# Two attention layers, a spiking feed-forward and a mixture of experts: the mask addition moved to the end of GpSimd's step, another feed-forward buffering, four result buffers

### Which function is being tuned?

```python
# layer 0 attention: 16 heads of 64, one shared key/value head, one null key
q = l2norm(q) * q_scale;  k = l2norm(k) * k_scale
sim = jnp.einsum('bhid,bjd->bhij', q, k) * SCALE + attn_bias   # relative positions, causal
sim = jnp.where(m, sim, neg)                                   # mask of the keys
out = jnp.einsum('bhij,bjd->bhid', softmax(sim), v)
return ln(out @ Wout, g_out)

# layer 0 feed-forward: x + mean of 5 spike steps
h = jnp.square(jax.nn.relu(x @ W_fc.T));  y = h @ W_proj.T
for _ in range(5):
    reset = (mem - 1 > 0);  mem = 0.9 * mem + y - reset;  spikes += (mem - 1 > 0)

# layer 1: attention without the l2 norms, then a block of 4-head attention and
# a mixture of 8 experts, top 2, beside a shared expert
h = silu(x @ W1.T) * (x @ W3.T);  eo = h @ W2.T
```

### What does the change do?

Three parts. (1) In each step of both attention layers POOL adds the mask to the bias after everything else instead of before the layer norm's power; the order within the other engines stays. (2) In the feed-forward `cT` is doubled and copied at f = 5 instead of f = 7; the hidden part uses two PSUM banks instead of four, and the product y alternates between `psQ` and `psS`, so that `fire` reads y from PSUM where it read `cur` from SBUF. (3) The experts' results and their row indices have four buffers instead of two. The regions of SBUF for the new buffers are declared accordingly.

```diff
@@ POOL, attention step
-                    t = i - 1
-                    if live(t):
-                        if isinstance(t, int) and t == 0:
-                            causal(L)
-                            pool.wait_ge(sem("l_mask"), nth(L, "mask", 1))
-                        reach(pool, sem("t_m0"), done + t)
-                        nc.gpsimd.tensor_tensor(masked[:], bias_t[:], negmask[:, bass.ds(t, 1), :].to_broadcast([P, H, S]),
-                                                ALU.add).then_inc(sem("t_bm"), 1)
                     t = i + 2
                     if live(t):
                         pool.wait_ge(sem("t_mv"), done + t + 1)
...
                         nc.gpsimd.tensor_tensor(by_head, by_head, rq[par][:].unsqueeze(2).to_broadcast([P, H, DH]),
                                                 ALU.mult).then_inc(sem("t_qs"), 1)
 
+                    t = i - 1
+                    if live(t):
+                        if isinstance(t, int) and t == 0:
+                            causal(L)
+                            pool.wait_ge(sem("l_mask"), nth(L, "mask", 1))
+                        reach(pool, sem("t_m0"), done + t)
+                        nc.gpsimd.tensor_tensor(masked[:], bias_t[:], negmask[:, bass.ds(t, 1), :].to_broadcast([P, H, S]),
+                                                ALU.add).then_inc(sem("t_bm"), 1)
@@ feed-forward, buffers
-        cT = [sb("ffn_work", f"cT{i}", [P, KD, GT], F32R) for i in range(2)]
+        region("second_cT", 8 * K, at=attw + 2 * 4 * KD * (INNER + KVN) + 4 * CH * D)
+        cT = [[sb(where, f"cT{i}{j}", [P, KD, GT], F32R) for j in range(2)] for i, where in enumerate(("ffn_work", "second_cT"))]
-        up_bank = (psQ[:, 0, :], psQ[:, 1, :], psW[:], psM[:])
+        up_bank = (psW[:], psM[:])
+        y_bank = (psQ, psS)
@@ ACT, feed-forward
-                    if f == FC - 1 and not last:
-                        act.wait_ge(sem("f_up"), FC * g + FC)
-                        ffn_in_hi(g + 1)
+                    if f == 5 and not last:
+                        ffn_in_hi(g + 1, 1 - par)
@@ DVE, the spike steps
-                    ins = nc.vector.scalar_tensor_tensor(step[:], cur[:], LIF_BETA, cur[:], ALU.mult, ALU.add)
+                    ins = nc.vector.scalar_tensor_tensor(wide(step), wide(cur), LIF_BETA, y, ALU.mult, ALU.add)
...
-                    ins = nc.vector.scalar_tensor_tensor(step[:], minus[:], LIF_BETA, cur[:], ALU.mult, ALU.subtract)
+                    ins = nc.vector.scalar_tensor_tensor(wide(step), wide(minus), LIF_BETA, y, ALU.mult, ALU.subtract)
@@ TensorE, feed-forward
-                reach(pe, sem("f_relu"), s - 3)
+                reach(pe, sem("f_relu"), s - 1)
...
                 if f == 0:
-                    reach(pe, sem("f_y"), g)
+                    reach(pe, sem("f_lif"), FIRES * (g - 1))
@@ experts, results
-        result = [sb("tile", f"result{i}", [P, D], F32) for i in range(2)]
+        region("result", 4 * K, at=place["bias"][0] - 4 * K)
+        result = [sb("result", f"result{i}", [P, D], F32) for i in range(4)]
-        idx = [sb("tile", f"idx{i}", [P, 1], I32) for i in range(2)]
+        idx = [sb("tile", f"idx{i}", [P, 1], I32) for i in range(4)]
```

More of the change, by code:

```diff
@@ L137, in loaded, with stored @@
     return 4 * (r - m) + 16
-def stored(r, par):
-    return 8 * (r - par)
+def stored(r, m):
+    return 4 * (r - m)
 def build(nc, a, out):
@@ L567, in _ @@
                 load_expert(p, p + 1, sem("e_last"))
-            for par in range(2):
-                sp.wait_ge(sem(f"e_stored{par}"), 16 * ROUTED // 2)
+            for m in range(4):
+                sp.wait_ge(sem(f"e_stored{m}"), 16 * ROUTED // 4)
             for g in range(GROUPS):
@@ L614, in causal @@
                 pool.wait_ge(sem("l_braw"), nth(L, "braw", 48))
-                pool.wait_ge(sem("t_rstd"), L["done"] + 3)
+                pool.wait_ge(sem("t_rstd"), L["done"] + 4)
                 if L["cosine"]:
                     pool.wait_ge(sem("t_rk"), 2)
-                    pool.wait_ge(sem("t_rq"), 1)
+                    pool.wait_ge(sem("t_qs"), 2)
                 else:
@@ L761, in fetch, with store_result @@
                                              in_offset=bass.IndirectOffsetOnAxis(ap=src[m][:], axis=0)).then_inc(sem(f"e_rows{m}"), 16)
-            def store_result(r, par):
+            def store_result(r, m):
                 apart(pool, (sem("e_idx"), r + 1),
                             (sem("e_out"), FIRST + r + 1))
-                nc.gpsimd.indirect_dma_start(out=results, out_offset=bass.IndirectOffsetOnAxis(ap=idx[par][:], axis=0),
-                                             in_=result[par][:], in_offset=None, bounds_check=SEQS * S * TOP_K - 1,
-                                             oob_is_err=False).then_inc(sem(f"e_stored{par}"), 16)
+                nc.gpsimd.indirect_dma_start(out=results, out_offset=bass.IndirectOffsetOnAxis(ap=idx[m][:], axis=0),
+                                             in_=result[m][:], in_offset=None, bounds_check=SEQS * S * TOP_K - 1,
+                                             oob_is_err=False).then_inc(sem(f"e_stored{m}"), 16)
             pool.wait_ge(sem("r_hot"), 1)
@@ L779, in _ @@
                 for m in range(4):
-                    store_result(4 * quad + m, m % 2)
+                    store_result(4 * quad + m, m)
                     fetch(4 * quad + m + 8, m)
             for r in range(ROUTED - 8, ROUTED):
-                store_result(r, r % 2)
+                store_result(r, r % 4)
             for g in range(len(SUM_STEP)):
@@ L903, in _, with ffn_in_hi @@
             attention(LAYERS[0], second_layer)
-            def ffn_in_hi(g):
+            def ffn_in_hi(g, par):
                 act.wait_ge(sem("f_cTp"), g + 1)
-                nc.scalar.activation(cT[0][:], psT[:], ACT.Copy).then_inc(sem("f_chi"), 1)
+                reach(act, sem("f_up"), FC * (g - 1))
+                nc.scalar.activation(cT[par][0][:], psT[:], ACT.Copy).then_inc(sem("f_chi"), 1)
             def ffn_relu(s, f):
@@ L910, in ffn_relu @@
                 reach(act, sem("f_lo"), s - 1)
-                nc.scalar.activation(hf[f % 2][:], up_bank[f % 4], ACT.Relu).then_inc(sem("f_relu"), 1)
+                nc.scalar.activation(hf[f % 2][:], up_bank[f % 2], ACT.Relu).then_inc(sem("f_relu"), 1)
             def ffn_hi(s, par):
@@ L919, in ffn_hi, with ffn_out, ffn @@
                 nc.scalar.activation(hT[par][0][:], hf[par][:], ACT.Copy).then_inc(sem("f_hi"), 1)
-            def ffn_out(g):
+            def ffn_out(g, par):
                 act.wait_ge(sem("f_dn"), FC * g + FC)
-                reach(act, sem("f_lif"), FIRES * g)
-                nc.scalar.activation(cur[:].rearrange("p (a n) -> p a n", a=2), psS[:], ACT.Copy).then_inc(sem("f_y"), 1)
-            def ffn(g, first=False, last=False):
+                reach(act, sem("f_lif"), FIRES * (g - 1) + 2)
+                nc.scalar.activation(cur[:].rearrange("p (a n) -> p a n", a=2), y_bank[par][:], ACT.Copy).then_inc(sem("f_y"), 1)
+            def ffn(g, par, first=False, last=False):
                 for f in range(FC):
-                    if f == FC - 1 and not last:
-                        act.wait_ge(sem("f_up"), FC * g + FC)
-                        ffn_in_hi(g + 1)
+                    if f == 5 and not last:
+                        ffn_in_hi(g + 1, 1 - par)
                     ffn_relu(FC * g + f, f)
@@ L933, in ffn @@
                     if f == 0 and not first:
-                        ffn_out(g - 1)
+                        ffn_out(g - 1, 1 - par)
                     if last and f == 2:
@@ L940, in ffn @@
                         split_out_hi()
[L942 to L948, removed]
+            ffn_in_hi(0, 0)
+            ffn(0, 0, first=True)
+            ffn(1, 1)
+            with act.Fori(1, GROUPS // 2 - 1) as pair:
+                ffn(2 * pair, 0)
+                ffn(2 * pair + 1, 1)
+            ffn(GROUPS - 2, 0)
+            ffn(GROUPS - 1, 1, last=True)
+            ffn_out(GROUPS - 1, 1)
             def block_weights(i):
@@ L1042, in expert_step @@
                     act.wait_ge(sem("e_dn"), t + 1)
-                    reach(act, sem(f"e_stored{par}"), stored(t - FIRST, par))
-                    nc.scalar.activation(result[par][:], psW[:, 0:D], ACT.Copy).then_inc(sem("e_out"), 1)
+                    reach(act, sem(f"e_stored{m}"), stored(t - FIRST, m))
+                    nc.scalar.activation(result[m][:], psW[:, 0:D], ACT.Copy).then_inc(sem("e_out"), 1)
                 t = i - 3
@@ L1305, in ffn_normalise, with ffn_in_lo @@
                 ins.then_inc(sem("f_c0"), 1)
-            def ffn_in_lo(g):
+            def ffn_in_lo(g, par):
                 dve.wait_ge(sem("f_chi"), g + 1)
-                nc.vector.tensor_tensor(cT[1][:], psT[:], cT[0][:].bitcast(F32), ALU.subtract).then_inc(sem("f_clo"), 1)
```

(67 more changed lines are left out.)

### What did one profiled run look like?

One profiled execution on the slowest core, in us unless ns is written; L12 is line 12 of the kernel. 1 busy time (PEld: TensorE's weight loads), 2 busy tenths in 40 slices (PEclk: granted clock), 3 DMA queues, 4 the chain that ended last, 5 costly groups with the idle time before them and its releaser, 6 DMA issues.

```text
span 1675.9 us, 40104 instructions
## 1 busy us (share of the span) xinstructions
PE 1389.0 (83%) x13102; PEld 1158.8 (69%) x13103; DVE 1270.9 (76%) x2457; ACT 911.7 (54%) x1960; POOL 925.2 (55%) x900
## 2 busy tenths in 40 slices
PE   2688888888859898858999999976899449999994
PEld 1566766767648777756777877865788437888883
DVE  4599999999845989998777777765887498444457
ACT  1466666666626555543565555544787326444444
POOL 1678888788726454433433443435887212777723
PEclk9799999999989899878999999998999569999997
DMA  6300000000021000000000000001000502222345
GB/s 185 80 8 5 5 5 5 6 5 5 5 46 31 0 0 0 0 3 23 7 6 5 6 6 5 6 6 45 15 14 15 161 22 80 96 96 95 93 150 173
DMA packets 89521, 63.63 MB, mean 38 GB/s; under 512 B 50798, under 2 KB 84337, under 8 KB 89458
## 3 DMA queue, kind: packets, MB, share of 16 engines
q1 hardware_dynamic: 82546, 44.98, 9.7%
q0 software_dynamic: 6912, 17.84, 3.4%
HBM read 39.18 MB, written 18.35 MB: 34 GB/s over the span
## 4 chain that ended last, share of the span: by engine, by line
PE 36%; DVE 7%; issue 5%; ACT 5%; POOL 2%; DVEq 0%; ACTq 0%; POOLq 0%
PE psQ L1990 8%; PE psW L1741 5%; PE psQ L1698 4%; PE psW L1972 4%; ACT oT L852 2%; PE psS L1713 2%; PE psS L1756 2%; PE psT L1675 1%; PE psM L1964 1%; PE psT L1980 1%; PE psW L1852 1%; PE psW L1904 1%; DVE both L1638 1%; PE psQ L1919 1%; PE psM L1686 1%
## 5 line engine op out<-in xcount | busy, mean ns | idle before, releaser
L639 POOL TENSOR_TENSOR pn<-ex,rden 128x1024 f32<-128x1024 f32 x64 | 122.0, 1906 | 296.9 <-DVE rden L1218 296.9
L1741 PE MATMUL psW<-wout,oT 128*128 128x256 f32 x1536 | 207.7, 289 | 32.8 <-ACT oT L852 19.7
L1741 PEld LDWEIGHTS psW<-wout,oT 128*128 128x128 f32 x1536 | 190.2, 193 | 49.2 <-ACT oT L852 30.1
L1698 PE MATMUL psQ<-wq,xT 128*128 128x512 f32 x768 | 202.6, 416 | 0.0
L1990 PE MATMUL psQ<-W,exT 128*128 (+1 forms) x624 | 172.4, 412 | 0.1
L689 POOL TENSOR_TENSOR hT<-hf,hT 128x512 fp32r<-128x512 f32 x64 | 106.0, 1660 | 118.1 <-ACT hT L919 118.1
L1698 PEld LDWEIGHTS psQ<-wq,xT 128*128 128x128 f32 x768 | 149.4, 202 | 30.0
L846 ACT ACTIVATE ex<-ex 128x1040 f32<-128x1040 f32 x64 | 68.5, 1071 | 138.4 <-DVE ex L1189 138.4
L1168 DVE TENSOR_TENSOR ex<-psS,masked_bias 128x1024 f32<-128x1024 f32 x64 | 78.4, 1224 | 83.9 <-PE psS L1756 67.2
L652 POOL TENSOR_TENSOR masked_bias<-bias_t,negmask 128x1024 f32<-128x1024 f32 x64 | 139.7, 2184 | 0.2
L1990 PEld LDWEIGHTS psQ<-W,exT 128*128 128x128 f32 x624 | 111.1, 192 | 19.1 <-issue 0.4
(11 more groups left out here) (288 smaller groups left out, 3671.7 us busy)
## 6 DMA issues: line engine op xcount, KB each, us to landing
both<-results SPq DMA_DIRECT2D x16, 512.0 KB, 8.4
raw_w<-W SPq DMA_DIRECT2D x27, 256.0 KB, 5.0
vv<-vp SPq DMA_DIRECT2D x256, 16.0 KB, 1.8
xf<-xf_all SPq DMA_DIRECT2D x4, 1024.0 KB
out<-X SPq DMA_DIRECT2D x8, 512.0 KB, 2.9
X<-x SPq DMA_DIRECT2D x1, 3584.0 KB, 16.9
raw_q<-Wq SPq DMA_DIRECT2D x2, 1024.0 KB, 6.6
bvv<-v_all SPq DMA_DIRECT2D x128, 16.0 KB, 1.8
```

The source lines that it names most:

```text
L639: nc.gpsimd.tensor_tensor(pn[:], ex[:, :, 0:S], rden[:].unsqueeze(2).to_broadcast([P, H, S]), ALU.mult).then_inc(sem("t_pn"), 1)
L1698: mm = nc.tensor.matmul(psQ[:, half, :], xT[u][:, k, :], wq[w][:, k, half * 512:half * 512 + 512], start=(k == 0 and j == 0), stop=(k == K ...
L1741: mm = nc.tensor.matmul(psW[:, 0:D], oT[u][:, c, :], wout[w][:, c, :], start=(u == 0 and c == 0 and w == 0), stop=(u == 1 and c == CH - 1))
```

### What were the times without the change?

| | |
|---|---|
| median of 3 runs | 1679.89 us (1679.59 to 1681.35) |
| the profiled execution | 1677.92 us, its span 1675.9 us |
| busy share PE, DVE, ACT, POOL | 83%, 76%, 54%, 55% |
| layer 0 attention, 200 to 300 us: busy PE, DVE, ACT, POOL | 84.96, 95.30, 63.41, 80.54 us, clock 1.00 |
| feed-forward, 650 to 700 us | 44.86, 46.62, 29.67, 26.39 us, clock 0.93 |
| layer 1 attention, 900 to 1000 us | 97.42, 73.14, 57.30, 42.35 us, clock 1.00 |
| experts, 1400 to 1500 us | 96.72, 56.98, 52.96, 66.30 us, clock 1.00 |
| one step of layer 0 (pn to pn, 308.15 to 321.09) | 12.94 us |
| one feed-forward group (611.56 to 642.01) | 30.45 us |

### What did the forecast say?

The prediction took layer 0 to be bound by the recurrence through POOL and DVE, no engine full, and layer 1 and experts by TensorE. 1680 + 20 (layer 0) - 22 (feed-forward) - 1 (rest) = 1677 us, range 1645 to 1694.

### What happened to the run time?

The edit cost 9.7% of the run time.

The changed kernel takes 1844.38 us (median of 8 runs, 1841.76 to 1845.91) against 1680.05 us before in the same comparison: 1.0975 times as long, 95% interval 1.0963 to 1.0987. The forecast was 1677 us.

What follows compares the result with a forecast made beforehand.

Steps and rivals of the forecast that it cites:

- will still wait for the scores: Layer 0 attention: DVE's score addition keeps waiting for the scores, with the subtraction 3.09 us after it.
- The part that was right and did not matter: Layer 0: scaling beats the subtraction, mask comes next, vp stands behind it; 13.7 us a step against 13.0, +20 us.
- small prices: Layer 0: qmx about 0.1 us instead of 1.08, power starting 1.6 us after qss was ready, scaling about 1.77 us alone.
- The feed-forward term: Feed-forward: cT wait of 4.0 us and most DVE stalls go; a group 27.3 us against 30.4, seven groups -22 us.
- Layer 1: Layer 1 and experts: TensorE busy over 96%, so the masks there and the four buffers give about -1 us.
- the feed-forward staying slow: Feed-forward: DVE also remains its limit, only 8 us come back there, and the kernel takes 1692 us.
- the subtraction keeping its turn: Layer 0: the subtraction still goes ahead of the scaling, 1 us gained a step, time near 1630 us.

### Why was the forecast wrong?

**The main cause.** POOL's mask addition for one tile is used by the first instruction of VectorE's next step. Put at the end of POOL's step of layer 0, it stands behind the power for the query norms and the scaling of the queries, and these wait for `qmx`, the 16-column floor under the query norms and the last instruction of VectorE's step. So both engines run in turn: `qmx`, power 2.91 us, scaling 1.90, mask 2.12, then VectorE's 11.2 us from the score addition to the next `qmx`. VectorE waits 7.1 us a step for the mask. It gets 2.5 us back because `qmx` and `vp` (a 64-column subtraction on the values) no longer stand behind POOL, and loses 0.75 to longer waits for ScalarE. So the step grew from 13.0 to 18.4 us and layer 0 by 160.6 us, of 163.6 us in all. With the mask alone put back, the kernel took 1665.5 us; with the mask left at the end but made one tile ahead, 1709.4 us and 13.6 us a step.

**The step that failed.** The forecast said that the score addition "will still wait for the scores" and counted the mask only by what it holds up when it collides. It placed POOL's and VectorE's instructions on one time axis from one `pn` (POOL's normalised probabilities) to the next, with the mask's end at 11.45 us and, before it, the end of VectorE's subtraction at 9.3, which comes behind the score addition. It did not ask which step's mask that addition reads: the one whose end it had drawn at 11.45. The kernel's code shows it: POOL's step i makes the mask for tile i-1, and VectorE's step i+1 begins with the score addition of tile i-1. The wait that the forecast put at nothing measured 7.1 us a step.

**The part that was right and did not matter.** The forecast also said that the scaling would get ahead of VectorE's subtraction, the mask would come next and `vp` would stand behind it, for 13.7 us a step. In the changed kernel none of this happens, since VectorE is idle while POOL works; `vp` takes 0.21 us. With the dependence taken out by making the mask a tile ahead, just this order appears, with a subtraction of 2.50 us, `vp` of 2.08, a step of 13.61 us and layer 0 longer by 17 us, where the forecast had 20. Its small prices were near: in its rows the power began 1.8 us after `qmx` started, where it read 1.6 us after the sum that `qmx` reads; `qmx` alone takes 0.18 us, not 0.1, and the scaling alone 1.90, not 1.77. The Trainium skill has the rule behind it ("SBUF — State Buffer", section "SBUF: two separate sides"): a VectorE instruction with two SBUF inputs and a GpSimd instruction that reads SBUF exclude each other for the whole of an instruction, and whoever starts first has the port. The trace agrees for POOL's 1024-column additions and products, by the 2.50 and 2.08 us above; for POOL's power it does not, since VectorE's small two-input additions beside its 2.91 us kept 0.17 to 0.25 us, and there the measurement decides.

**The feed-forward term.** The forecast gave 27.3 us for a group against 30.4, and -22 us for seven. A group takes 27.85 us, so its price was near. As forecast, the wait for `cT` (the feed-forward's transposed input) went, the spike steps that read y no longer stretch, and two PSUM banks brought new waits. But these new waits, 1.60, 1.47 and 0.58 us, are nearly as long as the 4.01 us that went; 2.3 of the 2.6 us gained are the two products behind the wait, which run at a granted clock of 1.00 and no longer at 0.50 (1.66 and 1.70 us, 2.93 and 2.76 before). The sum was off because two of the seven intervals were not 30.4 us before but 24.3 to 24.5, and one of them grew to 27.0. The whole stretch gave 15.5 us.

**Layer 1.** The forecast said about -1 us for layer 1 and the experts together, since TensorE was busy over 96%. It left out that the mask starts 0.9 us later there (behind the layer norm's power): VectorE then waits for the mask and no longer for the scores, and TensorE's busy time falls from 97 to 93 or 94 us in 100. The step went from 11.37 to 11.86 us, 15.9 us in all. With the mask back the steps are 11.39 us. Everything behind layer 1's attention, where the four result buffers act, gave 2.4 us in this trace, and 1.3 to 3.8 in the others with these buffers; which share the buffers have was not tried.

**The other sides that the forecast named,** the feed-forward staying slow and the subtraction keeping its turn, did not come about; the loss came from a place where the forecast had seen only a small one.

### What carries over to other kernels?

In a software pipeline, before an instruction is moved back in one engine's order, take the index of the tile that it makes and find which step of the other engine reads it first: everything that it now stands behind, and whatever that waits for, is added to that reader's step. If the chain closes on itself (the reader's own last result is what the moved instruction now waits behind), the two engines take turns, and the step becomes the sum of both engines' pieces: here 6.9 us on POOL and 11.2 on VectorE, with the gaps between them 18.4. Making the same thing one tile earlier at the same place takes this dependence out and shows in one run what the place alone costs.

### What was not expected of the hardware?

A very short instruction of VectorE can be held up until a long one of POOL ends: `qmx`, 128x16, took 0.18 us with POOL idle, and 1.38 us where the mask addition, placed ahead of the query power, had started 0.8 us before it. In the same kernel the scaling started 0.08 us ahead of the subtraction, and the subtraction took 1.7 us longer. POOL's power on 16 columns, 2.91 us, held up none of VectorE's small two-input instructions beside it: `sn` (the null key's scores) and its additions into `ex` kept their 0.17 to 0.25 us, while beside the scaling `sn` took 0.56.

TensorE's granted clock read 1.00 from 200 to 400 us before, in the middle of layer 0, and 0.83 and 0.85 in the same two stretches of 100 us after the change. The table by stretches of one step of the changed kernel (columns: stretch, length, busy time and count of PE, PEld, DVE, ACT, POOL, granted clock, DMA share, GB/s) shows when it falls:

```profile
306.00:308.00 2.00, 1.15 (x6) 0.60 (x4) 0.00 (x0) 0.00 (x0) 1.92 (x3) 1.00 0.00 0
308.00:310.00 2.00, 0.00 (x0) 0.00 (x0) 0.00 (x0) 0.00 (x0) 2.00 (x1) 0.80 0.00 0
310.00:312.00 2.00, 0.38 (x1) 0.28 (x1) 1.77 (x6) 0.00 (x0) 0.06 (x1) 0.50 0.00 0
...
314.00:316.00 2.00, 2.00 (x12) 1.75 (x9) 1.72 (x6) 1.49 (x2) 0.00 (x0) 0.50 0.04 8
316.00:318.00 2.00, 1.63 (x14) 1.40 (x13) 1.97 (x5) 2.00 (x5) 0.78 (x1) 0.99 0.12 25
```

While TensorE waits the 4.47 us for the score addition, the clock goes from 1.00 to 0.50, the lower of its two levels (1.2 of 2.4 GHz), and between 316 and 318 us, with TensorE at work again since 311.6, it reads 0.99. The step's length did not come from this: VectorE waited 7.2 us a step for the mask and 1.05 for ScalarE, which from the softmax's exponent to the squares ran without a pause, and it waited at no place for a product.
